# Taking the high terms of a split-precision accumulation first, with one wait per low part

## The chip, the cores and the metric

The kernel runs on one NeuronCore of a Trainium2 chip. The metric is the device time of one execution in microseconds (us). TensorE is called PE, VectorE DVE, ScalarE ACT, GpSimd POOL, and SyncE SP; SP issues the transfers here.

## What is computed

A macaron block over x of shape 8 x 1024 x 256, float32: half a mixture-of-experts feed-forward, causal attention with 16 heads, half a feed-forward again. Cut to what matters:

```python
x = x + 0.5 * ffn(layernorm(x))
x = x + attn(layernorm(x))            # qkv projection, causal softmax, output projection
x = x + 0.5 * ffn(layernorm(x))

def ffn(z):                           # z: 8192 tokens x 256
    scores = softmax(z @ W_gate)      # 7 experts
    w = top_2(scores), normalised to sum 1
    y = z @ W_expert.T                # one expert matrix for all
    return z @ W_shared.T + (w[0] + w[1]) * y + bias
```

With one expert matrix for all, the routed sum is y times the sum of the two weights of a token.

## The kernel before

The work is in three stages, with a barrier between them. Stage A (`stage_a`) runs over 16 chunks of 512 tokens: layer norm, feed-forward, second layer norm, q, k and v projection. Stage B (`stage_b`) runs over 32 groups of four heads and does attention. Stage C (`stage_c`) runs over 16 chunks of 512 tokens: output projection, layer norm, feed-forward.

Every matmul of weights is made from high and low parts. A value v is split into h, v rounded to the matmul's input type, and l = v - h. The product of v and w is hv*hw + hv*lw + lv*hw. The contraction has 256 rows, so two halves ch = 0 and 1 (KC = 2), and an accumulation is six matmuls into one bank. `project` (L169) issues them by half: for ch 0 the terms (h, h), (h, l), (l, h), then the same for ch 1. The third term of a half is the first to read the low part of the data.

The parts of a chunk are made so: PE transposes the normalised rows into two banks (`pe_transpose`, L262, matmuls at L268), ACT copies each bank to the high part (`act_high`, L272, copy at L275) and raises `xh_ready`, DVE subtracts that from the bank (`dve_low`, L277, subtraction at L280) and raises `xl_ready`. In stage C the attention output has the same treatment: POOL multiplies (L1510, `on`), ACT makes `oh` (L1550, `oh_ready`), POOL makes `ol` (L1515; for chunk 0 DVE, L1621; `ol_ready`).

PE reads the parts in four places, and before the first matmul of each it waits for both low parts of the chunk: tile 0 of the feed-forward of stage A (`Experts.pe_tile`, L317), the first q projection of stage A (`qkv`, L816, j = 0), tile 0 of the feed-forward of stage C (`Tail.pe_tile`, L1320) and tile 0 of the output projection (`project_out`, L1643). Further waits stand between that wait and the matmuls, for banks to be free (`yl_ready`, `acc_ready`, `x2_ready`).

The order on PE is written out by hand. In stage A a step c is: feed-forward tiles 0 to 2 of chunk c, transposes of the second norm of chunk c-1, tile 3 of chunk c, q, q and half of v of chunk c-1, transposes of the first norm of chunk c+1, the other half of v and k, k of chunk c-1. The last chunks are written out with parts of stage B's row maxima (`max_unit`, matmuls at L434) among them. In stage C a step c is: output projection tile 0 of chunk c, transposes of chunk c-1, output projection tiles 1 to 3 of chunk c, feed-forward tiles 0 to 3 of chunk c-1. Steps 2 to 14 of stage A and 2 to 15 of stage C are hardware loops, in which the values waited for come from registers.

On DVE, a step of stage C has: logits of chunk c-2, low parts of c-1, residual and statistics of c (L1592, L231), aggregates (L239), gate and outputs of c-2, sums of c-1. On ACT: high parts of c-1, exponentials, high parts `oh` of c+1, three tiles, four normalisations of c (L258), the fourth tile, two scalings. POOL makes rstd (L249) between them.

Of the kernel before, what the change touches and what calls it, by code (L numbers as in the profile page):

```python
# [27 lines left out]
B, T, E = 8, 1024, 256  # L28
# [6 lines left out]
KC = E // P  # L35
# [5 lines left out]
YL = E + NEXP + 1  # L41
# [127 lines left out]
def project(pe, out, lh, ll, rh, rl):  # L169

    terms = [(a[ch], b[ch]) for ch in range(KC) for a, b in ((lh, rh), (lh, rl), (ll, rh))]
    for n, (a, b) in enumerate(terms):
        last = pe.matmul(out, a, b, start=(n == 0), stop=(n == len(terms) - 1))  # L173
    return last


def pairs(eng, lo, hi, step):

    if (hi - lo) % 2:
        step(lo)  # L180
        lo += 1
    with loop(eng, 0, (hi - lo) // 2) as r:
        for k in range(2):
            step(r * 2 + (lo + k))
# [107 lines left out]
class Experts:  # L292
# [24 lines left out]
    def pe_tile(self, pe, k, t):  # L317
        n = k * TPC + t
        sh, ex = self.banks["F"][t % 2]
        if t == 0:  # L320
            pe.wait_ge(self.ln.xl_ready, k * KC + KC)

        if not (k is FIRST and t < 2):
            pe.wait_ge(self.yl_ready, n - 1)
            pe.wait_ge(self.acc_ready, n - 1)
        lh, ll = self.ln.tile(t)
        wh, wl = self.w
        cols = slice(W_EX, W_EX + YL)
        project(pe, ex[:, 0:YL], lh, ll, [wh[:, ch, cols] for ch in range(KC)], [wl[:, ch, cols] for ch in range(KC)])
        cols = slice(W_SH, W_SH + E)  # L330
        project(pe, sh[:, 0:E], lh, ll, [wh[:, ch, cols] for ch in range(KC)],
                [wl[:, ch, cols] for ch in range(KC)]).then_inc(self.ffn_ready, 1)
# [152 lines left out]
def stage_a(nc, psum, pairs_of_banks, const, io, scratch, ahead):  # L485
    ident, mhalf, zero, hbias, wh, wl, hold = const
    with ExitStack() as ctx:
# [16 lines left out]
        wl_ready = ar.sem("wl_ready")  # L504
# [310 lines left out]
        def _(pe):  # L815
            def qkv(c, js, first=False, last=False):  # L816

                th, tl = ln2.whole()
                for j in js:
                    kind, i = PROJ[j]  # L820
                    if j == 0:
                        pe.wait_ge(ln2.xl_ready, c * KC + KC)
                        if first:
                            pe.wait_ge(wl_ready, 2)
                    if last:

                        pe.wait_ge(ql_ready, c * NQK + max(j - 3, 0))
                        pe.wait_ge(qh_ready, c * QKV)
                    elif j in (0, 2):

                        pe.wait_ge(ffn.yl_ready, c * TPC + TPC + 3 + j // 2)
                        pe.wait_ge(ffn.acc_ready, c * TPC + TPC + 3 + j // 2)
                    elif j == 4 and not first:
                        pe.wait_ge(ql_ready, c * NQK)
                    bank = bank_of(last, j)
                    if kind == "qk":
                        cols = slice(W_QK + i * P, W_QK + (i + 1) * P)
                        project(pe, bank[:], [wh[:, ch, cols] for ch in range(KC)], [wl[:, ch, cols] for ch in range(KC)],
                                th, tl).then_inc(qkv_ready, 1)
                    else:  # L840
                        cols = slice(W_V, W_V + E)
                        for t in (2 * i, 2 * i + 1):
                            lh, ll = ln2.tile(t)
                            done = project(pe, bank[:, (t % 2) * E:(t % 2 + 1) * E], lh, ll,
                                           [wh[:, ch, cols] for ch in range(KC)], [wl[:, ch, cols] for ch in range(KC)])
                        done.then_inc(qkv_ready, 1)
# [443 lines left out]
class Tail:  # L1290
# [29 lines left out]
    def pe_tile(self, pe, k, t, first):  # L1320
        n, q = k * TPC + t, k * 2 + t // 2
        ex, sh = self.banks["X"][t % 2], self.banks["S"][t // 2]
        if t == 0:
            pe.wait_ge(self.ln.xl_ready, k * KC + KC)
        if not (first and t < 2):
            pe.wait_ge(self.yl_ready, n - 1)
        if t % 2 == 0 and not first:
            pe.wait_ge(self.acc_ready, q - 1)
        lh, ll = self.ln.tile(t)
        wh, wl = self.w  # L1330
        cols = slice(W_EX, W_EX + YL)
        project(pe, ex[:, 0:YL], lh, ll, [wh[:, ch, cols] for ch in range(KC)],
                [wl[:, ch, cols] for ch in range(KC)]).then_inc(self.ex_done, 1)
        cols = slice(W_SH, W_SH + E)
        half = sh[:, t % 2 * E:(t % 2 + 1) * E]
        twos, brow = self.bias_w
        pe.matmul(half, twos[:], brow[:], start=True, stop=False)  # L1337
        terms = [(a[ch], b[:, ch, cols]) for ch in range(KC) for a, b in ((lh, wh), (lh, wl), (ll, wh))]
        for i, (a, b) in enumerate(terms):
            last = pe.matmul(half, a, b, start=False, stop=(i == len(terms) - 1))  # L1340
        if t % 2 == 1:
            last.then_inc(self.sh_done, 1)
# [83 lines left out]
def stage_c(nc, psum, const, io, scratch, chunk):  # L1426
    ident, mhalf, zero, hbias, wh, wl, hold = const
    with ExitStack() as ctx:
# [212 lines left out]
        @block.tensor  # L1641
        def _(pe):
            def project_out(c, parity, later, tiles):  # L1643
                cols = slice(W_OUT, W_OUT + E)
                for t in tiles:
                    if t == 0:
                        pe.wait_ge(ol_ready, c * KC + KC)
                    if later and t % 2 == 0:
                        pe.wait_ge(x2_ready, c * 2 + t // 2 - 1)
                    toks = slice(t * P, (t + 1) * P)  # L1650
                    project(pe, o_bank[t // 2][:, (t % 2) * E:(t % 2 + 1) * E],
                            [oh[parity][:, ch, toks] for ch in range(KC)], [ol[parity][:, ch, toks] for ch in range(KC)],
                            [wh[:, ch, cols] for ch in range(KC)],
                            [wl[:, ch, cols] for ch in range(KC)]).then_inc(op_ready, 1)

            def step(c, parity, prev, here=True, first=False):
                if here:
                    project_out(c, parity, prev, (0,))
                if prev:
                    ln.pe_transpose(pe, c - 1, ident)  # L1660
                if here:
                    project_out(c, parity, prev, (1, 2, 3))
                if prev:
                    if first:
                        pe.wait_ge(bias_chain, 5)
                    for t in range(TPC):
                        ffn.pe_tile(pe, c - 1, t, first)

            step(0, 0, False)
            step(1, 1, True, first=True)  # L1670
            turns(pe, 2, NCHUNK, lambda c, parity: step(c, parity, True))
            step(NCHUNK, 0, True, here=False)
# [68 lines left out]
```

## Time and profile before

| | us |
|---|---|
| three runs of the kernel before | 1311.9, 1318.59, 1362.53 |
| their median | 1318.59 |
| span of the profiled execution | 1312.6 |

The profiled execution's time beyond its span is not shown; its span lies 6.0 us below the median. The profile is taken by the hardware: start and length of each instruction on each engine, what ended the idle time before it, and the clock that was granted to PE (1.00 is 2.4 GHz, 0.50 is 1.2 GHz). Matmuls are pipelined: the start of one to the start of the next is what one costs, and the length that is shown is longer. By the trace stage A ends at about 312 us, stage B at about 1111 us.

### The profile page before, as it was taken

How to read it: one execution, taken by the hardware profiler on the slowest of the kernel's cores; microseconds unless marked ns; L12 is line 12 of the kernel's file. 1: busy time of each engine (PE TensorE's matmuls, PEld its weight loads, DVE VectorE, ACT ScalarE, POOL GpSimd, SP SyncE). 2: the span in 40 equal slices, each digit the busy share in tenths (PEclk: the TensorE clock that was granted, in tenths of full speed). 3: DMA queues.
4: the chain of work that ended last, by engine and by line, in shares of the span. 5: the costliest groups of instructions: out<-in, count | busy, mean ns of one | idle time of the engine just before them, and what ended most of it. 6: DMA issues, size and time to landing. Idle time of an engine off the chain costs nothing. (4 is left out here: it accounts for less than half of the span.)

```text
span 1312.6 us, 36531 instructions
## 1 busy us (share of the span) xinstructions
PE 1236.5 (94%) x9331; PEld 832.4 (63%) x9331; DVE 1105.0 (84%) x3904; ACT 920.9 (70%) x1858; POOL 436.5 (33%) x843
## 2 busy tenths in 40 slices
PE   5999999997999999999999999999999996799996
PEld 5888888875555555555555555555555552699996
DVE  5788888867999999999999999999999994467775
ACT  3766666630787888888888888887888887356664
POOL 3333333301222322322322322322322222577772
PEclk8999999986899999999999999999999999799999
DMA  3555655882564564664664664664654753556651
GB/s 117 189 220 220 220 220 220 226 262 77 78 111 83 103 106 82 105 105 82 108 101 83 108 101 86 108 98 89 108 95 94 105 93 112 182 174 195 198 167 65
DMA packets 121853, 173.74 MB, mean 132 GB/s; under 512 B 44012, under 2 KB 71788, under 8 KB 121804
## 3 DMA queue, kind: packets, MB, share of 16 engines
q1 hardware_dynamic: 121816, 173.30, 56.4%
q8 instruction: 17, 0.28, 0.1%
q14 instruction: 20, 0.16, 0.0%
HBM read 96.08 MB, written 76.02 MB: 131 GB/s over the span
## 5 line engine op out<-in xcount | busy, mean ns | idle before, releaser
L441 DVE CUSTOM_DVE_ANT_0 junk<-banks,mask 128x768 bf16<-128x768 f32 (+7 forms) x1036 | 727.0, 753 | 9.1 <-issue 9.0
L1125 ACT ACTIVATE b_probs<-banks 128x512 f32<-128x512 f32 x1152 | 597.5, 609 | 133.3 <-PE banks L1230 129.2
L1249 PE MATMUL banks<-b_probs,b_vx 128*32 128x512 f32 (+3 forms) x3072 | 308.2, 496 | 4.3 <-ACT b_o L1110 1.9
L1230 PE MATMUL banks<-qs,ks 50*128 50x512 f32 (+3 forms) x1056 | 308.3, 390 | 0.8 <-ACT b_probs L1125 0.4
L434 PE MATMUL banks<-ks,qs 48*128 48x512 f32 (+3 forms) x1056 | 283.2, 389 | 13.8 <-DVE pm L441 11.4
L434 PEld LDWEIGHTS banks<-ks,qs 48*128 48x128 f32 x1056 | 171.7, 192 | 153.8 <-DVE pm L441 125.7
L166 POOL TENSOR_TENSOR hold_pool<-zero 128x1 f32<-128x1 f32 x192 | 37.4, 195 | 586.3 <-ACT b_probs L1125 441.4
L1230 PEld LDWEIGHTS banks<-qs,ks 50*128 50x128 f32 x1056 | 166.6, 187 | 26.9 <-ACT b_probs L1125 21.0
L1085 POOL TENSOR_SCALAR_AFFINE_SELECT b_probs<-b_probs 128x512 f32<-128x512 f32 x256 | 158.9, 639 | 0.0
L1230 PE MATMUL banks<-b_qs,b_ks 50*128 50x512 f32 (+2 forms) x480 | 142.6, 386 | 0.2
L1249 PEld LDWEIGHTS banks<-b_probs,b_vx 128*32 128x32 f32 x3072 | 70.6, 108 | 108.9 <-issue 82.4
L434 PE MATMUL banks<-b_ks,b_qs 48*128 48x512 f32 (+2 forms) x499 | 128.2, 375 | 3.3 <-DVE pm L441 3.3
L434 PEld LDWEIGHTS banks<-b_ks,b_qs 48*128 48x128 f32 x499 | 77.9, 184 | 68.5 <-DVE pm L441 56.1
L173 PE MATMUL banks<-wh,a_ln_xh 128*128 128x256 f32 (+1 forms) x384 | 115.0, 299 | 5.2 <-DVE a_ln_xl L280 4.2
L173 PE MATMUL banks<-wh,a_ln_xl 128*128 128x256 f32 (+1 forms) x384 | 111.3, 290 | 0.0
L173 PE MATMUL banks<-wl,a_ln_xh 128*128 128x256 f32 (+1 forms) x384 | 111.1, 289 | 0.0
L441 DVE DVE_READ_ACCUMULATOR2_ANT pm<- 128x1 f32 x1036 | 86.0, 83 | 0.0
L1230 PEld LDWEIGHTS banks<-b_qs,b_ks 50*128 50x128 f32 x480 | 76.5, 184 | 9.8 <-ACT b_probs L1125 6.8
L173 PEld LDWEIGHTS banks<-wh,a_ln_xh 128*128 128x128 f32 x384 | 75.3, 196 | 10.1 <-issue 5.1
L258 ACT ACTIVATE a_ln_xn<-a_x,a_ln_nbias,a_ln_rstd 128x256 f32<-128x256 f32 x124 | 69.8, 592 | 13.2 <-POOL a_ln_nbias L250 12.8
L173 PEld LDWEIGHTS banks<-wl,a_ln_xh 128*128 128x128 f32 x384 | 75.6, 197 | 0.8
L173 PEld LDWEIGHTS banks<-wh,a_ln_xl 128*128 128x128 f32 x384 | 75.5, 196 | 0.0
(121 smaller groups left out, 1908.6 us busy)
## 6 DMA issues: line engine op xcount, KB each, us to landing
scr_qk<-a_qk SPq DMA_DIRECT2D x64, 512.0 KB, 3.0
qs<-scr_qk SPq DMA_DIRECT2D x132, 128.0 KB, 4.5
ks<-scr_qk SPq DMA_DIRECT2D x132, 128.0 KB, 5.1
scr_o<-b_o SPq DMA_DIRECT2D x64, 256.0 KB, 2.4
b_qs<-scr_qk SPq DMA_DIRECT2D x66, 128.0 KB, 4.0
b_ks<-scr_qk SPq DMA_DIRECT2D x66, 128.0 KB, 4.4
scr_x<-a_x SPq DMA_DIRECT2D x16, 512.0 KB, 2.7
scr_v<-a_v SPq DMA_DIRECT2D x16, 512.0 KB, 3.6
```

Of the source, the lines that this page charges most:

```text
L166: pool.tensor_tensor(self.pool_out[:, col:col + 1], zero[:, 0:1], zero[:, 1:2], ALU.add)
L173: last = pe.matmul(out, a, b, start=(n == 0), stop=(n == len(terms) - 1))
L258: act.activation(self.xn[:, t, :], x[:, t, :], ACT.Identity, scale=self.rstd[:, t:t + 1], bias=self.nbias[:, t:t + 1]).then_inc(self.xn_re ...
L434: last = pe.matmul(bank[:, off:off + w], qs[head_rows(h, SROWS), h // 2, i * P:(i + 1) * P], ks[head_rows(h, SROWS), h // 2, k0:k0 + w], s ...
L441: ins = dve.tensor_tensor_reduce(self.junk[:, u % 2, off:off + w], pair[:, off:off + w], self.mask[:, 2 * BANK - w:2 * BANK], 1.0, 0.0, AL ...
L1085: ins = pool.affine_select(out=blk, in_=blk, compare_op=ALU.is_ge, fill=0.0, base=0, pattern=[[0, GH], [1, P]], channel_multiplier=-1)
L1125: act.activation(probs[:, PROB_BUF[s], h, :], score_bank(g, t, last)[:], ACT.Exp).then_inc(p_ready, 1)
L1230: done = pe.matmul(score_bank(g, t, last)[:, off:off + w], ks[g.buf][head_rows(h, SROWS_M), h // 2, j * P:(j + 1) * P], qs[g.buf][head_row ...
L1249: last = pe.matmul(o_bank[2 * D * h:2 * D * (h + 1), col:col + w], vx[g.buf][:, j, h, :], probs[:, PROB_BUF[src], h, off:off + w], start=( ...
```

## The change

A new helper, `project_late`, issues the same six matmuls in another order: for each half, behind a wait for that half's high part, the two terms that read it; then for each half, behind a wait for that half's low part, the one term that reads that. It takes the place of `project` in the four places above, for the first accumulation of a chunk alone, and the wait for both low parts that stood ahead of it is gone. The other accumulations keep their order. In the feed-forward tiles and in the projection the other waits now stand ahead of the first wait for the data.

```diff
+def project_late(pe, out, wh, wl, xh, xl, weights_left, high_ready, low_ready, base):
+
+    for ch in range(KC):
+        pe.wait_ge(high_ready, base + (ch + 1))
+        for w in (wh[ch], wl[ch]):
+            a, b = (w, xh[ch]) if weights_left else (xh[ch], w)
+            pe.matmul(out, a, b, start=(ch == 0 and w is wh[ch]), stop=False)
+    for ch in range(KC):
+        pe.wait_ge(low_ready, base + (ch + 1))
+        a, b = (wh[ch], xl[ch]) if weights_left else (xl[ch], wh[ch])
+        last = pe.matmul(out, a, b, start=False, stop=(ch == KC - 1))
+    return last
...
     def pe_tile(self, pe, k, t):
         n = k * TPC + t
         sh, ex = self.banks["F"][t % 2]
-        if t == 0:
-            pe.wait_ge(self.ln.xl_ready, k * KC + KC)
-
...
-        project(pe, ex[:, 0:YL], lh, ll, [wh[:, ch, cols] for ch in range(KC)], [wl[:, ch, cols] for ch in range(KC)])
+        eh, el = [wh[:, ch, cols] for ch in range(KC)], [wl[:, ch, cols] for ch in range(KC)]
+        if t == 0:
+            project_late(pe, ex[:, 0:YL], eh, el, lh, ll, False, self.ln.xh_ready, self.ln.xl_ready, k * KC)
+        else:
+            project(pe, ex[:, 0:YL], lh, ll, eh, el)
...
-                    if j == 0:
-                        pe.wait_ge(ln2.xl_ready, c * KC + KC)
-                        if first:
-                            pe.wait_ge(wl_ready, 2)
+                    if j == 0 and first:
+                        pe.wait_ge(wl_ready, 2)
...
-                        project(pe, bank[:], [wh[:, ch, cols] for ch in range(KC)], [wl[:, ch, cols] for ch in range(KC)],
-                                th, tl).then_inc(qkv_ready, 1)
+                        qh, ql = [wh[:, ch, cols] for ch in range(KC)], [wl[:, ch, cols] for ch in range(KC)]
+                        if j == 0:
+                            done = project_late(pe, bank[:], qh, ql, th, tl, True, ln2.xh_ready, ln2.xl_ready, c * KC)
+                        else:
+                            done = project(pe, bank[:], qh, ql, th, tl)
+                        done.then_inc(qkv_ready, 1)
```

`Tail.pe_tile` and `project_out` of stage C change in the same way, the first with `self.ln.xh_ready` and `self.ln.xl_ready`, the second with `oh_ready` and `ol_ready`.

## Rows read from the trace of the kernel before

**Rows 1.** Windows of 25 us: busy us (instructions) by engine, granted clock, DMA share, GB/s.
```profile
150.00:175.00 25.00, 24.34 (x170) 22.21 (x169) 20.23 (x72) 17.13 (x36) 10.41 (x20) 1.00 0.53 190
...
1225.00:1250.00 25.00, 24.28 (x202) 23.84 (x202) 19.33 (x75) 14.03 (x33) 19.38 (x25) 1.00 0.68 205
```

**Rows 2.** PE's waits, loops of stage A and C: us in total, times, longest.
```profile
PE banks L173 <- DVE a_ln_xl L280: 4.0, 12, 0.3
...
PE banks L173 <- DVE c_ln_xl L280: 3.9, 11, 0.4
```

**Rows 3.** Timeline of PE, stage A's loop: start, length, instruction, [idle before].
```profile
135.66 0.28 PE L173 MATMUL banks<-wl,a_ln_xh 128*128 128x256 f32 x1
135.78 0.28 PE L173 MATMUL banks<-wh,a_ln_xl 128*128 128x256 f32 x1
136.40 0.49 PE L173 MATMUL banks<-a_ln_xh,wh 128*128 128x512 f32 x1 [0.33 <-DVE a_ln_xl L280]
136.72 0.40 PE L173 MATMUL banks<-a_ln_xl,wh 128*128 128x512 f32 x1
136.96 0.40 PE L173 MATMUL banks<-a_ln_xh,wl 128*128 128x512 f32 x1
...
252.36 0.49 PE L173 MATMUL banks<-a_ln_xh,wh 128*128 128x512 f32 x1 [0.33 <-DVE a_ln_xl L280]
```

**Rows 4.** Timeline of ACT and DVE ahead of the matmul at 136.40.
```profile
134.22 1.08 ACT L275 CAST a_ln_xh<-banks 128x512 fp32r<-128x512 f32 x2
...
134.84 1.29 DVE L280 TENSOR_TENSOR a_ln_xl<-banks,a_ln_xh 128x512 fp32r<-128x512 f32 x2 [0.44 <-ACT a_ln_xh L275]
```

**Rows 5.** Timeline of PE: transposes of the second norm, head of tile 0.
```profile
133.59 1.03 PE L268 MATMUL banks<-ident,a_ln_xn 128*128 128x128 f32 x8
...
145.79 0.31 PE L173 MATMUL banks<-wh,a_ln_xh 128*128 128x264 f32 x1
145.94 0.28 PE L173 MATMUL banks<-wl,a_ln_xh 128*128 128x264 f32 x1
```

**Rows 6.** Timeline of DVE: low parts of the first norm, read by that tile 0.
```profile
144.18 1.28 DVE L280 TENSOR_TENSOR a_ln_xl<-banks,a_ln_xh 128x512 fp32r<-128x512 f32 x2
```

**Rows 7.** Timelines of DVE, ACT and PE over one chunk of stage C's loop.
```profile
1223.05 1.29 DVE L280 TENSOR_TENSOR c_ln_xl<-banks,c_ln_xh 128x512 fp32r<-128x512 f32 x2 [1.05 <-ACT c_ln_xh L275]
...
1229.79 2.08 ACT L258 ACTIVATE c_ln_xn<-c_x,c_ln_nbias,c_ln_rstd 128x256 f32<-128x256 f32 x4 [0.54 <-POOL c_ln_nbias L250]
...
1233.03 1.05 ACT L275 CAST c_ln_xh<-banks 128x512 fp32r<-128x512 f32 x2
...
1233.63 1.29 DVE L280 TENSOR_TENSOR c_ln_xl<-banks,c_ln_xh 128x512 fp32r<-128x512 f32 x2 [1.05 <-ACT c_ln_xh L275]
...
1224.60 0.38 PE L173 MATMUL banks<-wh,c_ln_xh 128*128 128x264 f32 x1 [0.35 <-DVE c_ln_xl L280]
...
1231.66 1.04 PE L268 MATMUL banks<-ident,c_ln_xn 128*128 128x128 f32 x8
```

**Rows 8.** Timelines of DVE and PE around the last projection of stage A.
```profile
282.80 1.29 DVE L280 TENSOR_TENSOR a_ln_xl<-banks,a_ln_xh 128x512 fp32r<-128x512 f32 x2 [1.04 <-ACT a_ln_xh L275]
...
284.14 0.80 PE L173 MATMUL banks<-a_ln_xh,wh 128*128 128x512 f32 x1 [0.91 <-DVE a_ln_xl L280]
...
287.00 1.33 PE L434 MATMUL banks<-ks,qs 48*128 48x512 f32 x3
```

**Rows 9.** Window of one microsecond: columns as in rows 1.
```profile
283.00:284.00 1.00, 0.23 (x2) 0.03 (x1) 1.00 (x2) 0.25 (x1) 0.00 (x0) 0.76 1.06 412
```

**Rows 10.** Timeline of PE: first accumulation of stage A, and the next one's start.
```profile
13.43 0.56 PE L173 MATMUL banks<-wh,a_ln_xh 128*128 128x264 f32 x1 [1.49 <-DVE a_ln_xl L280]
...
14.88 0.41 PE L173 MATMUL banks<-wh,a_ln_xh 128*128 128x256 f32 x1
```

**Rows 11.** Timelines of DVE and PE: last chunk's tile 0 in stage C.
```profile
1297.03 1.29 DVE L280 TENSOR_TENSOR c_ln_xl<-banks,c_ln_xh 128x512 fp32r<-128x512 f32 x2 [1.11 <-ACT c_ln_xh L275]
...
1298.37 0.39 PE L173 MATMUL banks<-wh,c_ln_xh 128*128 128x264 f32 x1 [2.35 <-DVE c_ln_xl L280]
```

More of the change, by code:

```diff
@@ L1322, in pe_tile @@
         ex, sh = self.banks["X"][t % 2], self.banks["S"][t // 2]
-        if t == 0:
-            pe.wait_ge(self.ln.xl_ready, k * KC + KC)
         if not (first and t < 2):
@@ L1331, in pe_tile @@
         cols = slice(W_EX, W_EX + YL)
-        project(pe, ex[:, 0:YL], lh, ll, [wh[:, ch, cols] for ch in range(KC)],
-                [wl[:, ch, cols] for ch in range(KC)]).then_inc(self.ex_done, 1)
+        eh, el = [wh[:, ch, cols] for ch in range(KC)], [wl[:, ch, cols] for ch in range(KC)]
+        if t == 0:
+            done = project_late(pe, ex[:, 0:YL], eh, el, lh, ll, False, self.ln.xh_ready, self.ln.xl_ready, k * KC)
+        else:
+            done = project(pe, ex[:, 0:YL], lh, ll, eh, el)
+        done.then_inc(self.ex_done, 1)
         cols = slice(W_SH, W_SH + E)
@@ L1645, in project_out @@
                 for t in tiles:
-                    if t == 0:
-                        pe.wait_ge(ol_ready, c * KC + KC)
                     if later and t % 2 == 0:
@@ L1650, in project_out @@
                     toks = slice(t * P, (t + 1) * P)
[L1651 to L1654, printed above, removed]
+                    out = o_bank[t // 2][:, (t % 2) * E:(t % 2 + 1) * E]
+                    lh, ll = [oh[parity][:, ch, toks] for ch in range(KC)], [ol[parity][:, ch, toks] for ch in range(KC)]
+                    ph, pl = [wh[:, ch, cols] for ch in range(KC)], [wl[:, ch, cols] for ch in range(KC)]
+                    if t == 0:
+                        done = project_late(pe, out, ph, pl, lh, ll, False, oh_ready, ol_ready, c * KC)
+                    else:
+                        done = project(pe, out, lh, ll, ph, pl)
+                    done.then_inc(op_ready, 1)
             def step(c, parity, prev, here=True, first=False):
```

## The prediction

> **What bounds the kernel now.** I read the table of windows first [rows 1]. In a stretch of the loop of the first stage (A) PE is busy 24.34 of 25 us, and in the loop of the last (C) 24.28 of 25, at full granted clock in both. So PE looks like the bound twice, with 0.66 and 0.72 us of idle per 25 us. The table of PE's waits says who ends that idle [rows 2]: in the loop of the first stage DVE's low part a_ln_xl, 12 times, in the loop of the last stage c_ln_xl, 11 times. These are the waits that the change takes apart. The middle stage (B) uses none of the changed code.
>
> A wait of PE is worth something only where PE is on the cycle that sets the period. The timelines decide that.
>
> First stage: six projections of the last chunk follow tile 3, and the last matmul of tile 3 starts at 135.78, the next at 136.40 [rows 3]. The step of that shape is 0.12 (135.66 to 135.78), so 0.50 us are lost, and the matmul after the wait takes 0.32 to the next start where the projection's own step is 0.235 (136.72 to 136.96, 0.24 as printed), 0.09 more. PE is then gapless up to the next such place. From 136.40 to 252.36 there are seven chunks, 16.57 us each [rows 3]; 16.57 less 0.59 is 15.98. The wait's releaser hangs on PE: PE's transposes at 133.59 [rows 5], ACT's high parts from 134.22, DVE's low parts from 134.84 to 136.13 [rows 4]. PE is in the cycle, and the 0.59 is on the path.
>
> Last stage: there the cycle closes without PE [rows 7]. DVE's low parts start at 1223.05; behind them on DVE come the residual, the statistics and the aggregate, then POOL's rstd, ACT's four normalisations from 1229.79 to 1231.87, two scalings, the high parts at 1233.03, and the next low parts at 1233.63: 10.58 us, the period, and PE's matmul at 1224.60 only hangs on it.
>
> **The change, part by part.** Each chunk's first accumulation keeps its six matmuls, with their weights and sizes; only their order changes, four high terms and then two low ones. No DMA, no work of ACT, DVE or POOL is added or moved. What is added is waits: four stand where one stood, twice a chunk in either outer stage, so six more on PE's queue per chunk.
>
> (a) Loop of the first stage. The high parts are there at about 134.76 and 135.30 (halves of [rows 4]); PE wants them at 135.90. The four high terms take 4 x 0.235 = 0.94 us, to 136.84; the low parts come at 135.49 and 136.13. Nothing is left to wait for, and 0.59 us per chunk go. 12 chunks show the wait [rows 2]; the two before them wait less, and I count them together as one: 13 x 0.59 = 7.7 us.
>
> What is late next is tile 0. PE starts it at 145.79 [rows 5]; its own low parts ended at 145.46 [rows 6], 0.33 earlier, which is near the 0.27 that lies between DVE's end at 136.13 and PE's start at 136.40 [rows 3, 4]. DVE's chain up to there does not get faster, so PE, 0.59 ahead, would arrive at 145.20, too early. But tile 0 is changed too: its low terms are the fifth and sixth of steps of 0.12, wanted at 145.68 and 145.80, and the second low part is ready at 145.46 plus at most 0.27, 145.73. It holds by 0.07. This is why both places must change.
>
> (b) End of the first stage. The last chunk's projection waits until 284.14, and its six matmuls last until 287.00 at half clock (1.2 of 2.4 GHz), 0.48 each on average [rows 8]; the granted clock fell in the microsecond from 283 to 284 [rows 9]. The high parts are there from about 282.8 and 283.3 (DVE starts on the first at 282.80 [rows 8]), and PE's work before it ends near 283.2. Six steps from 283.2 end near 285.7 at half clock, 1.3 us earlier; at full clock, with the last low part at 284.09, near 284.8, 2.2 us earlier. DVE and ACT wait for PE here. I take 1.3, because the fall lies before the place that changes.
>
> (c) Start of the first stage. The first six matmuls go from 13.43 to 14.88 [rows 10]; with only the last of them left at 13.43, 1.1 us go. The step is 0.24 there and 0.12 later, so if the clock rises at the same moment as before only half is kept: between 0.5 and 1.1, I take 0.8.
>
> (d) Start of the last stage: nothing. PE's wait for c_ol shrinks, but PE's transposes behind it wait for ACT's normalisation, which POOL reaches only after the same c_ol. If that cover were gone, five half-clock steps of 0.24, 1.2 us, would come.
>
> (e) Loop of the last stage: nothing. PE would be about half a microsecond earlier at the transposes of 1231.66, and they need the fourth normalisation, which ends at 1231.87 [rows 7]. PE's idle moves from c_ln_xl to c_ln_xn. Were PE the bound after all, its 11 waits of 3.9 us in sum [rows 2] and the restart of 0.1 behind each would give 5.0 us.
>
> (f) End of the last stage. The last tile 0 starts at 1298.37, right behind DVE's low parts (1297.03 + 1.29 = 1298.32) [rows 11]. Then PE carries the chain to the end, and five steps of 0.12 less are 0.6 us.
>
> (g) The added waits. A wait that is met costs little: the step at the head of tile 0, behind four waits with register values, is 0.15 and not 0.12 [rows 5]. The other end: in the loop PE starts 0.27 us after the low part [rows 3, 4], at the unrolled end 0.05 after it [rows 11]. In both, two more waits follow; in the loop their values come out of registers. That makes 0.1 us for such a wait when PE's queue has nothing buffered. Six more are between 0 and 0.6 us a chunk. I take 0, since the queue stands ahead of the array while PE is gapless.
>
> Sum: 7.7 + 1.3 + 0.8 + 0.6 = 10.4 us. The profiled execution's span is 1312.6; it becomes 1302.2. What lies around that span is not shown, and the median of the three runs is 6.0 above it, inside their own spread (1311.9 to 1362.5); on the median the forecast is 1308.
>
> **The rivals.**
>
> Waits that eat the gain. If the six waits cost their 0.1 each, (a) is left with nothing, and 2.7 us remain: 1316. For it speaks the 0.27 against 0.05, against it tile 0's 0.15. The same time comes if tile 0's margin of 0.07 fails at each chunk by half a microsecond. The Trainium skill (Advanced Engine Details and Errata, Miscellaneous Facts) puts a sequencer's reading of a semaphore at 50 to 100 ns; six more in each of 16 chunks are an estimated 4.8 to 9.6 us, which would leave 1313 to 1318. By that page the 0.1 us of (g) is a read's price, and the trace agrees only where the queue was not ahead.
>
> The clock stays up. If PE's shorter stand before the last projection keeps the clock from falling [rows 9], the matmuls from there to the end of the stage run at twice the speed; 284 to about 304 is 20 us of them, so about 10 us more: 1298. Against it: the 0.76 in that microsecond shows the fall at about 283.5, and PE's work up to 283.2 is what it was.
>
> The last stage's loop gains as well, (e): 1303. Against it, the closed cycle.
>
> Slower. Each wait that is not yet met when PE comes to it costs 0.27 + 0.09 = 0.36 us instead of one such stop a chunk. With four more unmet waits a chunk that is 1.44 us: 16 chunks of the first stage lose 23 less the 10.4, and 16 of the last lose 1.44 less the 0.35 of idle that PE has there [rows 7], 17. Sum +30: 1349. It decides from 0.59 / 0.36, two extra stops a chunk. Against it: the times in (a) show all four met.
>
> **How the numbers follow.** Forecast as summed, within some 3 us: 0.60. Waits or tile 0 eat most of it: 0.18. Clock stays up: 0.11. Last loop gains: 0.04. Slower rival: 0.05; something else that lengthens it: 0.02. The likeliest, 1308, has its own range of 1303 to 1314. For 8 in 10 I go from 1297, below the clock's 1298, to 1319, no change; that leaves out the slower rival and the outer run-to-run spread. Over 2% is 26 us, about what a measurement of this kernel can tell from no change: faster by that needs the clock and the last loop together, 0.03; slower by that is the slower rival, 0.05; within it 0.92.
>
> **What would show it.** Right: PE's waits for a_ln_xl gone from the loop, period 15.98; in the last stage the period still 10.58, with idle before the transposes and not before tile 0. (b) and (c) show as earlier ends of those six matmuls. Wrong: a period of 16.4 or more with idle between the six matmuls (waits), or idle for a_ln_xl at tile 0; a last stage with a period under 10.5; no stretch at half clock after 283.

## The result, and the profile after

| | before | after |
|---|---|---|
| median, us | 1314.88 (6 executions) | 1296.80 (6 executions, 1296.43 to 1298.88) |
| ratio | | 0.9873 [0.9851, 0.9894] |
| span of the profiled execution, us | 1312.6 | 1295.0 |
| mean granted clock of that execution | 0.968 | 0.974 |

The change makes the kernel faster by 1.3%, 18.1 us between the medians, 17.6 between the spans. The forecast was a gain of 10.4 and a time of 1308, with a range from 1297 to 1319: the time came out 11.2 below the forecast, just outside the range. Some of that is the luck of the first executions: over all executions listed below the medians are 1313.15 and 1297.40, 15.8 us or 1.2% apart.

Windows of the changed kernel, as in [rows 1]: one in either outer loop, then three near the end of the first stage. Columns: length, PE, PEld, DVE, ACT, POOL busy (instructions), granted clock, DMA share, GB/s.

```profile
150.00:175.00 25.00, 25.00 (x175) 23.19 (x174) 22.03 (x73) 16.76 (x34) 8.63 (x18) 1.00 0.61 222
1205.00:1230.00 25.00, 24.67 (x203) 23.82 (x202) 18.63 (x63) 16.32 (x38) 19.77 (x24) 1.00 0.61 185
...
275.00:276.00 1.00, 1.00 (x5) 0.59 (x4) 1.00 (x5) 0.00 (x0) 0.00 (x0) 1.00 1.06 398
283.00:284.00 1.00, 1.00 (x6) 0.69 (x5) 0.62 (x4) 0.42 (x1) 0.00 (x0) 1.00 0.00 0
292.00:293.00 1.00, 0.00 (x0) 0.00 (x0) 1.00 (x6) 0.00 (x0) 0.00 (x0) 0.50 0.38 132
```

In the first stage's loop PE no longer has any idle. The window at 283 shows what was not forecast: full clock, where [rows 9] fell to 0.76; here half clock comes only at 292, when the stage has done its projections.

PE's waits after, in the loops of the first stage and of the last (the answer to [rows 2]):

```profile
PE banks L449 <- DVE a_ln_xl L294: 0.2, 1, 0.2
...
PE banks L282 <- ACT c_ln_xn L272: 1.6, 10, 0.2
```

The twelve waits for a_ln_xl are gone; the one left is outside the loop's body, at its exit. In the last stage the idle stands before the transposes now, for c_ln_xn.

PE's timeline over one chunk of the first stage's loop (start, length, instruction; L183 are the high terms, L187 the low ones):

```profile
129.86 1.03 PE L282 MATMUL banks<-ident,a_ln_xn 128*128 128x128 f32 x8
...
132.18 0.40 PE L183 MATMUL banks<-a_ln_xh,wh 128*128 128x512 f32 x1
...
133.10 0.63 PE L187 MATMUL banks<-a_ln_xl,wh 128*128 128x512 f32 x2
133.57 0.39 PE L173 MATMUL banks<-a_ln_xh,wh 128*128 128x512 f32 x1
...
141.97 0.41 PE L187 MATMUL banks<-wh,a_ln_xl 128*128 128x264 f32 x2
...
145.79 1.03 PE L282 MATMUL banks<-ident,a_ln_xn 128*128 128x128 f32 x8
```

From transposes to transposes it is 15.93 us, where [rows 3] gave 16.57; 15.98 was forecast. The six steps from 132.18 to 133.57 are gapless at 0.23, and tile 0's low terms run right behind its high ones, so the margin of 0.07 held (the second low part ends at 141.73 and is read at 142.09; less the 0.27 from an end to a start, 0.09).

PE's timeline at the stage's end, answering to [rows 8]:

```profile
273.51 0.73 PE L449 MATMUL banks<-ks,qs 48*128 48x512 f32 x3
274.17 0.50 PE L183 MATMUL banks<-a_ln_xh,wh 128*128 128x512 f32 x1
...
275.20 0.63 PE L187 MATMUL banks<-a_ln_xl,wh 128*128 128x512 f32 x2
275.76 0.78 PE L449 MATMUL banks<-ks,qs 48*128 48x512 f32 x3
...
293.89 1.22 PE L449 MATMUL banks<-ks,qs 48*128 48x512 f32 x4 [1.94 <-PEq L502]
```

And DVE's low parts there:

```profile
273.80 1.29 DVE L294 TENSOR_TENSOR a_ln_xl<-banks,a_ln_xh 128x512 fp32r<-128x512 f32 x2 [1.04 <-ACT a_ln_xh L289]
```

PE goes from the maximum unit into the projection without a stand, and its six matmuls end at 275.76, 11.24 earlier than 287.00 in [rows 8]. The line behind the change of stage (PEq, PE's sequencer) stands at 293.89; the same one was at 312.55 before. So 18.7 us are won by there, and about 1 is lost behind it. The forecast had 9.8 by there (7.7, 0.8 and 1.3); most of the other 8.9 is the stretch at half clock, which this profile does not have before 292.

PE's timeline at the start of the first stage, answering to [rows 10], and at the last tile 0 of the last stage, answering to [rows 11]:

```profile
12.13 0.56 PE L183 MATMUL banks<-wh,a_ln_xh 128*128 128x264 f32 x1
...
13.49 0.71 PE L187 MATMUL banks<-wh,a_ln_xl 128*128 128x264 f32 x2
14.00 0.41 PE L173 MATMUL banks<-wh,a_ln_xh 128*128 128x256 f32 x1
...
1280.80 0.35 PE L187 MATMUL banks<-wh,c_ln_xl 128*128 128x264 f32 x1
1281.36 0.39 PE L187 MATMUL banks<-wh,c_ln_xl 128*128 128x264 f32 x1 [0.21 <-DVE c_ln_xl L294]
1281.59 0.28 PE L1356 MATMUL banks<-c_brow,c_twos 128*128 128x256 f32 x1
```

DVE's low parts of that tile 0:

```profile
1280.02 1.29 DVE L294 TENSOR_TENSOR c_ln_xl<-banks,c_ln_xh 128x512 fp32r<-128x512 f32 x2 [1.11 <-ACT c_ln_xh L289]
```

And, of the kernel before, PE's line behind its last tile 0:

```profile
1299.22 0.28 PE L1337 MATMUL banks<-c_brow,c_twos 128*128 128x256 f32 x1
```

The next accumulation starts at 14.00 instead of 14.88: 0.88. At the end the next one starts 0.28 behind the last low part (1281.59 less 1281.31), before 0.90 (1299.22 less 1298.32): 0.62.

### The profile page after: what moved, and what is told of

Same layout as the page of the kernel before. It is cut to its first block and busy times, and to the rows that moved or that the text cites. A ratio compares the mean times of both kernels' runs of the same rounds, so it can differ in the third digit from the quotient of the medians.

```text
span 1295.0 us, 36687 instructions
## 1 busy us (share of the span) xinstructions
PE 1229.2 (95%) x9331; PEld 828.1 (64%) x9331; DVE 1105.2 (85%) x3904; ACT 919.2 (71%) x1858; POOL 435.4 (34%) x843
## 5 line engine op out<-in xcount | busy, mean ns | idle before, releaser
L449 PE MATMUL banks<-ks,qs 48*128 48x512 f32 (+3 forms) x1056 | 281.1, 387 | 13.2 <-DVE pm L456 11.1
L1247 PEld LDWEIGHTS banks<-qs,ks 50*128 50x128 f32 x1056 | 167.0, 188 | 27.6 <-ACT b_probs L1142 20.5
L173 PE MATMUL banks<-wh,a_ln_xh 128*128 128x256 f32 (+1 forms) x352 | 103.3, 293 | 4.1 <-DVE a_ffn_acc L358 4.1
L173 PE MATMUL banks<-wh,a_ln_xl 128*128 128x256 f32 (+1 forms) x352 | 100.6, 286 | 0.0
L173 PE MATMUL banks<-wl,a_ln_xh 128*128 128x256 f32 (+1 forms) x352 | 100.1, 284 | 0.0
L163 DVE MEMSET hold_dve<- 128x1 f32 x662 | 39.1, 59 | 44.3 <-PE banks L449 29.5
L173 PEld LDWEIGHTS banks<-wh,a_ln_xh 128*128 128x128 f32 x352 | 67.9, 193 | 5.2 <-issue 4.6
L173 PEld LDWEIGHTS banks<-wl,a_ln_xh 128*128 128x128 f32 x352 | 67.8, 193 | 0.7
```

Source lines behind the costliest of these rows:

```text
L163: dve.memset(self.dve_out[:, col:col + 1], 0.0)
L449: last = pe.matmul(bank[:, off:off + w], qs[head_rows(h, SROWS), h // 2, i * P:(i + 1) * P], ks[head_rows(h, SROWS), h // 2, k0:k0 + w], s ...
L1247: done = pe.matmul(score_bank(g, t, last)[:, off:off + w], ks[g.buf][head_rows(h, SROWS_M), h // 2, j * P:(j + 1) * P], qs[g.buf][head_row ...
```

## The experiments

Sixteen runs, each beside the kernel before on the same chip. Below, a stand is a stretch in which PE idles, a fall is a fall of the granted clock from 1.00 to 0.50, and the last place is the last chunk's q projection, the end of the first stage. Every execution is listed with its span and its mean granted clock, and that turned out to be the key. Inside one kernel the span follows the clock: a straight line for each kernel with a common slope, fitted to all 179 executions, gives 1.00 us (+-0.07) per 0.001 of mean clock, with 1.3 us of scatter left. "At equal clock" below is the distance between these lines. The kernel before has a mean clock of 0.9678 to 0.9687 on each of the four chips, so executions of different chips stand together here.

| version | executions | median us | mean clock | span at equal clock, against before |
|---|---|---|---|---|
| before | 69 | 1313.15 | 0.9682 | 0 |
| changed | 18 | 1297.40 | 0.9722 | -11.1 +- 0.7 |
| last place alone | 10 | 1309.92 | 0.9714 | +0.2 +- 0.9 |
| all but the last place | 11 | 1301.36 | 0.9689 | -11.1 +- 0.9 |
| before, stand filled | 10 | 1313.35 | 0.9701 | +1.6 +- 0.9 |
| all but the last place, stand filled | 4 | 1301.75 | 0.9717 | -9.5 +- 1.4 |
| waits per part, old order of terms | 10 | 1301.45 | 0.9699 | -11.0 +- 0.9 |
| changed, stage change filled | 4 | 1302.71 | 0.9725 | -6.8 +- 1.4 |
| changed, stand at the last transposes filled | 6 | 1299.97 | 0.9715 | -10.5 +- 1.1 |
| first stage's loop: q projection alone | 10 | 1311.97 | 0.9691 | 0.0 +- 0.9 |
| first stage: tile 0 alone | 10 | 1309.62 | 0.9684 | -2.4 +- 0.9 |
| last stage alone | 10 | 1311.35 | 0.9695 | +0.1 +- 0.9 |
| changed, each wait three times | 7 | 1308.85 | 0.9696 | -4.2 +- 1.0 |

### The last place: does the shorter stand keep the clock up?

Alone, from the kernel before:

```diff
                     if j == 0:
-                        pe.wait_ge(ln2.xl_ready, c * KC + KC)
+                        if not (last):
+                            pe.wait_ge(ln2.xl_ready, c * KC + KC)
...
+                        if j == 0 and last:
+                            done = project_late(pe, bank[:], qh, ql, th, tl, True, ln2.xh_ready, ln2.xl_ready, c * KC)
```

> The kernel before, with the new order (high terms first, a wait per low part) in one place alone: the last chunk's q projection, at the end of the first stage. Theory 1, the stand of TensorE before that projection is what lets the granted clock fall: with the stand cut by about a microsecond the clock stays at 1.00 from 283 to about 291, as in the changed kernel, and the end of the first stage comes 8 to 10 us earlier; span about 1303. Theory 2, the clock stayed up in the changed kernel because the whole loop had been shifted by 9 us against something else: the fall at about 283.5 stays, the six matmuls end 1 to 1.3 us earlier, span about 1311.5. In both the loop's period stays at 16.57 us.

Measured: 1309.93, ratio 0.9981 [0.9964, 0.9999]; profiled span 1312.3. PE's timeline in that profile:

```profile
271.06 0.62 PE L448 MATMUL banks<-ks,qs 48*128 48x512 f32 x3 [1.87 <-issue]
...
286.00 0.79 PE L183 MATMUL banks<-a_ln_xh,wh 128*128 128x512 f32 x1
```

Its windows, with columns as above:

```profile
283.00:284.00 1.00, 0.67 (x4) 0.33 (x4) 0.76 (x4) 0.76 (x2) 0.00 (x0) 1.00 0.96 373
285.00:286.00 1.00, 1.00 (x3) 0.68 (x4) 0.92 (x2) 0.54 (x1) 0.00 (x0) 0.50 1.07 384
```

The stand before the projection is gone, and the clock fell all the same, at 284.0, while PE was still at the transposes, behind its earlier stands (1.87 us at 269, and 0.94 between 281.8 and 283.8). Neither theory has this: theory 1's 8 to 10 us did not come, and the median is 3.4 below that of the kernel before in the same set (1313.29), more than theory 2's 1.

The other way round, the changed kernel with that one place put back:

```diff
-                    if j == 0 and first:
-                        pe.wait_ge(wl_ready, 2)
+                    if j == 0:
+                        if not (not last):
+                            pe.wait_ge(ln2.xl_ready, c * KC + KC)
+                        if first:
+                            pe.wait_ge(wl_ready, 2)
...
-                        if j == 0:
+                        if j == 0 and not last:
                             done = project_late(pe, bank[:], qh, ql, th, tl, True, ln2.xh_ready, ln2.xl_ready, c * KC)
```

> The changed kernel, with the last chunk's q projection alone put back to the old order and its one wait ahead of all six matmuls. Theory 1 (the stand before that projection): the clock falls to half near 275 again, for some 20 us, and 8 to 10 us come back; span 1303 to 1305, the loop's period still 15.94 us. Theory 2 (the shift of the loop): the clock stays up there, and only about 1 us comes back; span 1296.

Measured: 1303.07 in that set, profiled span 1303.6, the line behind the stage change at 303.11 instead of 293.89. PE's timeline:

```profile
274.68 0.80 PE L173 MATMUL banks<-a_ln_xh,wh 128*128 128x512 f32 x1 [0.90 <-DVE a_ln_xl L294]
```

Its windows:

```profile
273.00:274.00 1.00, 0.78 (x5) 0.48 (x3) 0.66 (x2) 0.80 (x2) 0.00 (x0) 1.00 1.04 397
275.00:276.00 1.00, 1.00 (x3) 0.81 (x3) 0.86 (x4) 0.00 (x0) 0.00 (x0) 0.50 0.53 189
```

That is what theory 1 forecast, in time and clock. But two profiles can't settle what differs between executions, so the kernel before was profiled again, unchanged:

> The kernel before, unchanged, profiled once more. If the fall of the clock at about 283.5 is a property of the program, it is there again at the same place and lasts to about 304; span 1312 to 1313. If it comes and goes from run to run, this profile may show the clock at 1.00 there, and the span would be near 1304.

Its span was 1315.0. PE's timeline at the loop's exit, and three windows:

```profile
271.63 0.66 PE L434 MATMUL banks<-ks,qs 48*128 48x512 f32 x3 [1.86 <-issue]
```

```profile
273.00:274.00 1.00, 1.00 (x4) 0.81 (x3) 0.80 (x4) 0.00 (x0) 0.00 (x0) 0.50 1.06 156
283.00:284.00 1.00, 0.90 (x5) 0.48 (x3) 0.29 (x2) 0.72 (x2) 0.00 (x0) 1.00 1.05 410
286.00:287.00 1.00, 1.00 (x5) 0.81 (x5) 0.00 (x0) 0.59 (x1) 0.00 (x0) 0.50 1.03 385
```

The clock was at half from 272 to 276 and from 285 to 296, not from 283 to 304 as in the first profile, the first time right behind a stand of 1.86 us at 270 that the first profile has with 0.54. So neither the place nor the length of the fall belongs to the program.

### Filling the stand with matmuls of no use

```diff
             max_unit(3)
+            for _ in range(4):
+                pe.matmul(bank_of(True, 0)[:], ahead.qs[0][0:SROWS, 0, 0:P], ahead.ks[0][0:SROWS, 0, 0:BANK], start=True, stop=True)
```

> The kernel before in the old order everywhere, with four matmuls of no use added on TensorE between the last tile's work and the last q projection; their result is overwritten by that projection. They fill part of the stand and read only what has long been there. Theory 1 (an idle TensorE lets the clock fall): the clock stays at 1.00 after 283, the stage's end comes about 8 to 9 us earlier, though six matmuls of the projection still wait for the last low part; span about 1304. Theory 2 (the shift, or the order of the terms itself): the clock falls as before, and the time is that of the kernel before or a microsecond above it; span 1312 to 1314.

Measured: 1313.34, ratio 0.9999 [0.9977, 1.0021]; profiled span 1312.0. The profile goes as theory 1 has it up to the stage's end; a window of it:

```profile
285.00:286.00 1.00, 1.00 (x6) 0.54 (x4) 0.52 (x4) 0.00 (x0) 0.00 (x0) 1.00 0.94 339
```

And PE's timeline, the last line being the one behind the stage change:

```profile
284.34 0.51 PE L173 MATMUL banks<-a_ln_xh,wh 128*128 128x512 f32 x1 [0.43 <-DVE a_ln_xl L280]
...
304.24 1.23 PE L434 MATMUL banks<-ks,qs 48*128 48x512 f32 x4 [1.61 <-PEq L487]
```

The projection starts as late as in [rows 8], the clock stays up, and the line behind the stage change comes 8.3 us earlier (304.24 for 312.55). That is the price of one such fall in one execution. Nearly all of it was lost again: 4.0 us in the middle stage, whose half-clock stretch lasted from 300 to 342 and not to 339 from a start at 310, the rest in the last stage (0.9) and its end (2.7). Ten executions show no gain. Nor does this one profile show that the added matmuls kept the clock up: tile 0 alone, below, keeps it up with the whole stand.

The same four matmuls in the changed kernel with its last place undone:

> The changed kernel with its last q projection in the old order, as in the experiment before, and four matmuls of no use on TensorE ahead of it, whose result the projection overwrites. Theory 1 (what TensorE does in that stand sets the clock): the clock stays up from 274 to the stage's end, and the 6 us that the old order cost come back but for the projection's own 1 us; 1297 to 1299. Theory 2 (the new order itself, or chance): 1303, as without the four matmuls.

Measured: 1301.75, from 1294.65 to 1304.59; profiled span 1302.8. The clock fell at 273.4, just as the first of the added matmuls started (273.39), so its profile decides nothing; four executions with mean clocks from 0.968 to 0.977 don't either.

### Chance or place

The changed kernel once more, on another chip than the four runs above:

> The changed kernel, unchanged, beside the others on one chip. Theory 1 (the shorter stand at the last q projection keeps the clock up, reliably): a median near 1297, with little spread, a mean granted clock of 0.974 in every execution, the end of the first stage at full clock. Theory 2 (the clock at the stage's end is a matter of chance from one execution to the next, whatever stands before it): spans that scatter by some 10 us like those of the kernel before, with mean clocks from 0.963 to 0.974.

Measured: 1300.21, from 1295.45 to 1308.25, mean clocks from 0.963 to 0.974; ratio 0.9898 [0.9866, 0.9931]. The small spread of the first six executions is not the rule: theory 2's scatter is there. To separate the odds from the work, the changed kernel and the one with the last place undone were run side by side, on another chip again:

> The changed kernel once more, in five rounds, beside the version with the last q projection undone. Theory A: at an equal granted clock the change is worth 11 us wherever it is measured, and its last place lowers the odds that the clock falls at the first stage's end; mean clock 0.972, median 1297 to 1299. Theory B: the odds are the same for every kernel; mean clock 0.968 to 0.970, median 1301 to 1302, the same as with the last place undone but for 1 us.

> The changed kernel with the last chunk's q projection in the old order, in five rounds. Theory A (the last place lowers the odds of a fall): mean clock 0.968, median 1303, 4 to 5 us above the changed kernel. Theory B (chance alone): the changed kernel's mean clock, and 1 us above its time.

Measured: 1298.40 (ratio 0.9887 [0.9854, 0.9921]) and 1301.29 (0.9902 [0.9874, 0.9931]). This time the changed kernel's own profile shows the fall; its windows:

```profile
272.00:273.00 1.00, 0.83 (x7) 0.64 (x6) 0.14 (x2) 0.58 (x2) 0.00 (x0) 1.00 1.06 412
274.00:275.00 1.00, 1.00 (x4) 0.81 (x3) 1.00 (x3) 0.00 (x0) 0.00 (x0) 0.50 1.05 385
```

In this pair the mean clocks are 0.9722 and 0.9695 and the medians 2.9 us apart, between theory A's 4 to 5 and theory B's 1. Over all executions the two kernels are the same at equal clock (-11.1 both), and their mean clocks are 0.9722 and 0.9689, apart by 0.0033 +- 0.0020. Taken together, the versions with a wait per part at the last place (changed, last place alone, old order of terms: 38 executions) have 0.9714, those with the old one (before, last place undone, and the three single places below: 110) 0.9685, apart by 0.0029 +- 0.0012, which is 2.9 us by the slope; without the six executions that raised the question it is 0.0024 +- 0.0012. So the record is for theory A, as a matter of odds: the last place lowers them, it does not decide them. Of the eight profiles with the new last place and no added matmul ahead of it, four show a fall before the stage change, of the seven with the old one, six. Where they begin fits this. With the old last place, four profiles have a fall that begins in the stand before the projection or up to 0.6 us behind it (at 283.5 in the first profile, 274.0 and 274.8 with the last place undone, 289.4 with the q projection alone), and two have one that begins while PE is still at the transposes. With the new one there is no such stand; three of the four begin at the transposes and one 0.3 us into the projection. A change of the last place cannot take away what begins ahead of it.

### The wait or the order?

```diff
     for ch in range(KC):
         pe.wait_ge(high_ready, base + (ch + 1))
         for w in (wh[ch], wl[ch]):
...
-    for ch in range(KC):
         pe.wait_ge(low_ready, base + (ch + 1))
```

> The changed kernel with the four waits kept, one for each high and low part, but the six terms in the old interleaved order: high, high, low of the first half, then of the second. Theory 1 (what pays is that TensorE waits for one part instead of all; the order adds nothing): the last low part is read by the sixth step in either order and the first by the third, 0.36 us after the start of a projection, so the period stays 15.94 us and the time 1297. Theory 2 (the high terms must come first): the third step meets a low part that is not there in the loop, a part of the 0.59 us a chunk comes back, period 16.1 to 16.4, 1299 to 1305.

Measured: 1301.45, profiled span 1301.3. No wait in the loop, the period is 15.93 us (from 56.13 to 247.33 in twelve chunks), and at equal clock it stands with the changed kernel. PE's timeline in the loop (L186 are the low terms):

```profile
131.82 0.40 PE L183 MATMUL banks<-a_ln_xh,wl 128*128 128x512 f32 x1
132.06 0.39 PE L186 MATMUL banks<-a_ln_xl,wh 128*128 128x512 f32 x1
132.29 0.39 PE L183 MATMUL banks<-a_ln_xh,wh 128*128 128x512 f32 x1
```

The first low part is read by the third step and does not hold it up. What pays is that PE no longer waits for all parts at once; taking the high terms first adds nothing to a wait per part here. Not run: the high terms first with one wait for both low parts, which by the times of [rows 4] would find both of them there. Once more, in five rounds:

> The changed kernel with a wait per part but the terms in the old interleaved order, in five rounds. Theory A: the stand before the last q projection is as short as in the changed kernel, so its mean clock is that of the changed kernel, 0.972, and its time within 1 us of it. Theory B: mean clock about 0.969 whatever the order, and the time of the version with the last place undone less 1 us.

Measured: 1301.20, profiled span 1294.5; over ten executions a mean clock of 0.9699, between the two theories. Whether the order matters for the odds stays open.

### One place at a time

The q projection in the loop, without the last chunk:

```diff
                     if j == 0:
-                        pe.wait_ge(ln2.xl_ready, c * KC + KC)
+                        if not (not last):
+                            pe.wait_ge(ln2.xl_ready, c * KC + KC)
...
+                        if j == 0 and not last:
+                            done = project_late(pe, bank[:], qh, ql, th, tl, True, ln2.xh_ready, ln2.xl_ready, c * KC)
```

> The kernel before, with the new order in one place alone: the first q projection of each chunk in the first stage's loop (the last chunk's, tile 0 and the last stage stay as they were). Theory 1 (both places must change, as the prediction has it): TensorE comes 0.59 us earlier to tile 0, whose low parts are no earlier, waits there, and the period stays 16.5 to 16.57 us; time as before, 1313. Theory 2 (one place is enough, VectorE's chain moves forward with TensorE): period 15.98, 7.7 us less, 1305.

Measured: 1311.97, ratio 0.9991 [0.9964, 1.0019], period 16.60. PE's waits in the loop:

```profile
PE banks L173 <- DVE a_ln_xl L294: 4.5, 12, 0.4
```

PE's timeline at tile 0:

```profile
130.69 0.38 PE L173 MATMUL banks<-wh,a_ln_xh 128*128 128x264 f32 x1 [0.35 <-DVE a_ln_xl L294]
```

Theory 1: the same twelve waits, moved to tile 0.

Tile 0 of the first stage:

```diff
-        if t == 0:
-            pe.wait_ge(self.ln.xl_ready, k * KC + KC)
-
...
+        if t == 0:
+            project_late(pe, ex[:, 0:YL], eh, el, lh, ll, False, self.ln.xh_ready, self.ln.xl_ready, k * KC)
```

> The kernel before, with the new order in tile 0 of the first stage alone. Theory 1 (both places must change; tile 0 had no wait of its own): the wait ahead of the q projection stays, the period stays 16.57 us, only the start of the stage gains 0.8 us; 1312 to 1313. Theory 2 (tile 0 is where the loop gains): period near 16 us, 1305.

Measured: 1309.61, ratio 0.9991 [0.9963, 1.0020], period 16.53, the q projection still waiting 3.9 us in twelve times. Theory 1 again; the start of the stage gains (2.4 at equal clock, more than the 0.8; the period's 0.04 makes 0.5 of it in twelve chunks). Its profile is the counterexample for the clock: with the old last place and its whole stand, nothing fell before the stage change. PE's timeline:

```profile
282.60 0.51 PE L173 MATMUL banks<-a_ln_xh,wh 128*128 128x512 f32 x1 [0.90 <-DVE a_ln_xl L294]
```

The window:

```profile
283.00:284.00 1.00, 1.00 (x6) 0.70 (x4) 0.78 (x4) 0.00 (x0) 0.00 (x0) 1.00 1.04 401
```

Both places of the last stage, here the second:

```diff
-                    if t == 0:
-                        pe.wait_ge(ol_ready, c * KC + KC)
...
+                    if t == 0:
+                        done = project_late(pe, out, ph, pl, lh, ll, False, oh_ready, ol_ready, c * KC)
```

> The kernel before, with the new order in the last stage alone (tile 0 and the output projection); the first stage is as before. Theory 1 (the last stage's loop is a cycle that closes without TensorE): the period stays 10.57 us, its idle goes from the low part to the transposes, 0.6 us less at the end; 1312.5 to 1313.5, no difference that can be measured. Theory 2 (TensorE sets that pace): period 10.2, 5 us less, 1308.

Measured: 1311.35, ratio 0.9989 [0.9965, 1.0013], period 10.57; the idle in the loop is that of the changed kernel, as PE's waits say:

```profile
PE banks L282 <- ACT c_ln_xn L272: 1.6, 10, 0.2
```

### What a wait costs

```diff
-        pe.wait_ge(high_ready, base + (ch + 1))
+        for _ in range(3):
+            pe.wait_ge(high_ready, base + (ch + 1))
```

and the same for the low parts.

> The changed kernel with each wait of the new accumulation issued three times in a row: sixteen more waits on TensorE's queue per chunk in each outer stage, all met by then. Theory 1 (TensorE's queue stands ahead of the array, a met wait costs nothing): period of the first stage 15.94 us as without them, 1297 to 1300. Theory 2 (0.1 us for each, the upper bound of the prediction): 1.6 us more per chunk, period 17.5, some 25 us more in the first stage, 1320 or above. Between them the period tells the price: its growth divided by sixteen.

Measured: 1308.85, period 16.24 (from 56.27 to 251.13 in twelve chunks), 0.31 more than 15.93. Nearly all of that stands at one spot, in PE's timeline (L189 are the low terms):

```profile
134.21 0.63 PE L189 MATMUL banks<-a_ln_xl,wh 128*128 128x512 f32 x2
...
143.07 0.69 PE L189 MATMUL banks<-wh,a_ln_xl 128*128 128x264 f32 x2
```

The q projection's low terms take 0.63 as without the extra waits, with steps of 0.23; tile 0's, with steps of 0.12, take 0.69 for 0.41. The loads of their weights (PEld) show where:

```profile
143.01 0.19 PEld L189 LDWEIGHTS banks<-wh,a_ln_xl 128*128 128x128 f32 x1
143.37 0.19 PEld L189 LDWEIGHTS banks<-wh,a_ln_xl 128*128 128x128 f32 x1 [0.17 <-issue]
```

The second comes 0.36 behind the first, 0.24 more than a step, and so in all twelve chunks of the loop. So the eight extra waits of tile 0 cost 0.28 together, 0.035 each on average, but not evenly: six are hidden almost wholly, and the two ahead of the last term cost up to 0.12 each. A reading of this, not shown by itself, is that PE's queue stood ahead of the array until then and no longer did there. Short steps alone don't do it: in the last stage's loop tile 0 has steps of 0.12 too, and its low terms take 0.41 with the extra waits. Why it does not run dry there is not shown. The changed kernel's own four waits cost nothing that shows. Between the theories, and near the first in the period's growth. The loop gives 3.7 of the 6.9 us that it lies above the changed kernel at equal clock; the profile shows a stand of 3.35 us for issue at the loop's exit, which would make up the rest if the other executions have it too.

### Two tries to do better

Into the changed kernel, at the stage change (`fill(n)` issues n matmuls of no use; two more stand ahead of each of the first maximum tiles of the middle stage):

```diff
+            pe.wait_ge(qh_ready, (NCHUNK - 1) * QKV + 3)
             for u in range(4 + QKV, UNITS_IN_A):
+                fill(3)
                 max_unit(u)
+            fill(8)
```

> The changed kernel with matmuls of no use on TensorE in its waits at the change from the first to the middle stage (three ahead of each of the last three maximum units, eight behind them, two ahead of each of the first maximum tiles of the middle stage). Theory 1 (a TensorE that stands is what lets the clock fall): the half-clock stretch from 291 to 320 goes or shrinks, and if TensorE sets the pace there up to 10 us go; 1287 to 1294. Theory 2 (VectorE's maxima set the pace in that stretch, or the clock falls all the same): 1296 to 1299, the added matmuls at best hidden.

Measured: 1302.71. The clock fell nevertheless, at 292, and the half-clock stretch grew to 37.5 us from 27.3. A window in it:

```profile
293.00:294.00 1.00, 1.00 (x3) 0.78 (x3) 0.79 (x2) 0.00 (x0) 0.00 (x0) 0.50 0.00 0
```

A PE that is 1.00 busy at half clock: being busy with added matmuls didn't bring the clock back there, and with the wait ahead of them they cost 4 us at equal clock. The smaller fill ahead of the last chunk's transposes:

```diff
             max_unit(2)
+            pe.wait_ge(qh_ready, (NCHUNK - 2) * QKV + 3)
+            for _ in range(3):
+                pe.matmul(bank_of(True, 0)[:], ahead.qs[0][0:SROWS, 0, 0:P], ahead.ks[0][0:SROWS, 0, 0:BANK], start=True, stop=True)
             pe.wait_ge(ahead.m_read, banks_read(1))
```

> The changed kernel with three matmuls of no use, whose result is overwritten, on TensorE ahead of the last chunk's transposes in the first stage, where it still stands 0.6 us. Theory A (each stand there adds to the odds of a fall): mean clock 0.973 to 0.975, median 1295 to 1297, below the changed kernel. Theory B (chance alone): the changed kernel's clock and time, 1299 to 1302.

Measured: 1299.97, mean clock 0.9715; profiled span 1295.5. Theory B. No version beat the changed kernel.

## Why the forecast failed, point by point

- **(a), the loop, 7.7: right.** From the transposes at 50 to those of the last loop step it is 207.13 us instead of 215.32, 8.2 less. The period came out at 15.93 for 15.98. That both places must change held: either alone leaves the period at 16.53 to 16.60.
- **(c) and (f): right where they were read.** 0.88 and 0.62 for 0.8 and 0.6. Of the 0.88, 0.56 is left at the transposes at 50 (50.19 for 50.75). The last stage alone should show the 0.6 and has +0.1 +- 0.9, which doesn't decide it.
- **(d) and (e): right.** The last stage alone moves the time by 0.1 +- 0.9, its period stays.
- **(g), the waits: right.** The four waits of the changed kernel cost nothing that shows, and the upper bound of 0.1 for a wait with nothing queued is near the 0.12 at most of the two exposed waits. By the Trainium skill (Advanced Engine Details and Errata, Miscellaneous Facts) a sequencer's reading of a semaphore takes 50 to 100 ns; the 0.12 at most is compatible with that, and the average of 0.035 over eight waits lies below it because most of them were hidden. No run here shows the reading alone.
- **(b) failed: "I take 1.3, because the fall lies before the place that changes."** It took one execution's fall of the clock for a property of the program that the change can't touch. Its own rows don't bear that out: PE's work ended near 283.2 and the fall came at 283.5, inside the stand that the change takes away, not before it. And the second trace of the same kernel has the falls in other places. The runs showed in its place: the fall of the first profile was worth 8.3 us, and the last place lowers the odds of a fall, by 2.9 us on average. The profiled execution of the changed kernel had none, so its line behind the stage change came 18.7 earlier and not 9.8. The rival that comes nearest, the clock staying up, had 0.11; that the time fell near its 1298 is luck in part, since later executions of the changed kernel have the fall. The 1.3 itself is not seen at the end either: the six matmuls did start 1.0 earlier behind the last transposes (2.73 for 3.71), but at equal clock this place is worth 0.1 +- 1.0 (the changed kernel against the one with it undone).
- **"The median of the three runs is 6.0 above it ... on the median the forecast is 1308": failed too.** 1318.59 was the median of three; 69 more executions have 1313.15. That alone lifted the forecast by 5.4, about half of the error.

The account, over all executions: 1308 less 1297.40 is 10.6. Of it 5.4 is the base, 0.7 the sum at equal clock (11.1 for 10.4, within its +- 0.7), 3.9 the mean clock (0.0039 at 1.00 us per 0.001), and the last 0.6 is the difference between medians and means, and rounding. Of the 3.9, 2.9 +- 1.2 is what the last place does to the odds; the rest is within the uncertainty of the mean clocks. The first six executions lay 0.6 below 1297.40, which makes the 11.2.

## What to carry to other kernels

Where PE waits for the last of several parts and closes the cycle itself, one wait per part takes the stop away, if every later place on the same cycle gets the same; the order of the terms did not have to change for it here. Where a trace shows the clock falling near the place of a change, read the mean clock of several executions, compare kernels at equal clock, and give the fall a chance instead of a place. A median of three executions that differ by several us is no base for a forecast of ten.

## What was not expected

- One program's half-clock stretches differ between executions, in place and length: at the end of the first stage 20.5 us in one profile of the kernel before, 3.4 and 10.2 in another; in three profiles of the changed kernel none, none and 6.8. The mean clock went from 0.963 to 0.975 for the changed kernel, some 13 us of span.
- At the exit of the first stage's loop PE stood 0.54 us in one profile of the kernel before, put down to DVE's low parts, and 1.86 in the next, put down to issue, with nothing else in the trace to explain it. Four of the eighteen profiles have such a stand, of 1.75 to 3.35 us. What sets this, and what in an execution decides when the clock falls, was not tried.
- None of the four fills with matmuls of no use made a kernel faster; the one whose profile kept the clock up through the end of the first stage lost nearly all of the 8.3 us again by the end.
